# A graph network's message stage: one broadcast weighing for four, and two more normalizations on ScalarE

### What is the reference?

```python
x = _layernorm(x + gat(x, src, dst, ...))
em = concatenate([x[src], x[dst]], axis=-1)
em = relu(layer_norm(em @ msg_w + msg_b, msg_g, msg_beta))
em = em * edge_weights[:, None]
msgs = segment_sum(em, dst, num_segments=num_nodes)
messages = msgs / (counts + 1e-08) * valid
gate = sigmoid(x @ gate_w + gate_b)
h_new = relu(layer_norm(concatenate([x, messages], axis=-1) @ upd_w + upd_b, upd_g, upd_beta))
x = _layernorm(x + (gate * h_new + (1.0 - gate) * x))
```

### What does the change do?

The four weighings of a group (maximum with 0, times the edge's weight), each an instruction of 128 columns with one weight per partition, become one instruction of 512 columns that reads the four weights broadcast along the features. It stands ahead of the group's four additions, where the four stood between them. In the message stage alone, seven of a chunk's eight last normalizations are done on ScalarE and one on VectorE, where it was five and three.

```diff
-    OUT_SPLIT = 5
+    OUT_SPLIT, OUT_SPLIT_B = 5, 7
...
                     if chunk.back(3).on(CHUNKS):
-                        norm2.dve_apply(dve, chunk.back(3), 0, range(OUT_SPLIT, T))
+                        norm2.dve_apply(dve, chunk.back(3), 0, range(OUT_SPLIT_B, T))
...
-                        def weigh_message(t):
-                            V.tensor_scalar(z[:, t, :], z[:, t, :], 0.0, w_edge[:, bass.ds(old.n * QT + t, 1)],
-                                            ALU.max, ALU.mult).then_inc(s_w6, 1)
+                        w = w_edge[:, bass.ds(old.n * QT, QT)].rearrange("p (k a) -> p k a", a=1)
+                        V.scalar_tensor_tensor(out=z, in0=z, scalar=0.0, in1=w.to_broadcast([EP, QT, F]), op0=ALU.max,
+                                               op1=ALU.mult).then_inc(s_w6, 1)
...
-                            dve.wait_ge(s_w6, j + 1)
+                            dve.wait_ge(s_w6, old.n + 1)
...
-                        weigh_message(0)
                         for t in range(QT):
-                            if t + 1 < QT:
-                                weigh_message(t + 1)
                             add_message(t)
...
                     if chunk.back(3).on(CHUNKS):
-                        norm2.act_apply(act, chunk.back(3), 0, range(OUT_SPLIT))
+                        norm2.act_apply(act, chunk.back(3), 0, range(OUT_SPLIT_B))
```

### Where does the old version spend its time?

One profiled execution on the slowest core, in us unless ns is written; L12 is line 12 of the kernel. 1 busy time (PEld: TensorE's weight loads), 2 busy tenths in 40 slices (PEclk: granted clock), 3 DMA queues, 4 the chain that ended last, 5 costly groups with the idle time before them and its releaser, 6 DMA issues. The chain is left out here.

```text
span 2737.5 us, 37408 instructions
## 1 busy us (share of the span) xinstructions
PE 1510.3 (55%) x7126; PEld 1212.6 (44%) x7126; DVE 2095.9 (77%) x5882; ACT 1724.2 (63%) x7133; POOL 1578.0 (58%) x1313
## 2 busy tenths in 40 slices
PE   0088888888788810000003666666566666477775
PEld 0066676776677610000002444445444444366664
DVE  4368677677778689977762888887798888688887
ACT  0168677677777600266653777777777777577775
POOL 0177676677667644000006877776767775088887
PEclk9967555556555555555555666665766666677776
DMA  3334343343344300133335565555555554233332
GB/s 116 126 119 134 118 128 122 114 126 124 119 129 125 99 8 0 40 127 128 128 128 134 151 161 144 145 152 143 152 148 142 154 144 119 83 100 106 106 107 66
DMA packets 177869, 322.55 MB, mean 118 GB/s; under 512 B 67066, under 2 KB 74712, under 8 KB 177184
## 3 DMA queue, kind: packets, MB, share of 16 engines
q1 hardware_dynamic: 90484, 231.93, 23.8%
q0 software_dynamic: 87200, 88.94, 15.6%
HBM read 167.73 MB, written 128.18 MB: 108 GB/s over the span
## 5 line engine op out<-in xcount | busy, mean ns | idle before, releaser
L832 POOL DMA_INDIRECT arena<-in_x,idx x400 | 574.4, 1436 | 153.4 <-issue 106.6
L595 PE MATMUL bank<-ident,arena 128*128 128x128 f32 (+1 forms) x1184 | 241.7, 350 | 429.0 <-ACT arena L501 343.6
L625 PE MATMUL bank<-w_ut,arena 128*128 128x129 f32 (+1 forms) x1968 | 450.8, 365 | 0.0
L464 DVE BATCH_NORM_STATS2 norm_st<-arena 128x6 f32<-128x256 f32 (+1 forms) x1084 | 387.4, 418 | 47.3 <-DMA arena<-in_x 38.0
L534 ACT ACTIVATE arena<-arena,norm_nb,norm_r 128x128 f32<-128x128 f32 (+1 forms) x990 | 401.0, 481 | 15.3 <-DVE norm_nb L508 15.3
L611 ACT ACTIVATE arena<-bank 128x512 f32<-128x512 f32 (+1 forms) x296 | 169.7, 590 | 346.6 <-PE bank L595 284.8
L625 PEld LDWEIGHTS bank<-w_ut,arena 128*128 128x128 f32 (+1 forms) x1968 | 346.9, 249 | 78.3 <-issue 65.0
L595 PEld LDWEIGHTS bank<-ident,arena 128*128 128x128 f32 (+1 forms) x1184 | 180.5, 183 | 447.3 <-ACT arena L501 344.9
L1284 POOL DMA_INDIRECT edge_feat<-x_rows,idx x200 | 310.5, 1552 | 61.0 <-issue 60.1
L1511 POOL DMA_INDIRECT out_rows<-arena,idx x200 | 268.6, 1343 | 81.0 <-issue 75.5
L1284 POOL DMA_INDIRECT edge_feat<-g_rows,idx x200 | 251.1, 1256 | 92.9 <-POOL idx L1278 47.5
(11 more groups left out here) (239 smaller groups left out, 4038.3 us busy)
## 6 DMA issues: line engine op xcount, KB each, us to landing
out_rows<-arena SPq DMA_DIRECT2D x98, 512.0 KB
arena<-c_rows SPq DMA_DIRECT2D x50, 512.0 KB, 4.1
arena<-in_x POOLq DMA_DIRECT2D x50, 512.0 KB, 8.1
arena<-in_x SPq DMA_DIRECT2D x48, 512.0 KB
xs_rows<-arena SPq DMA_DIRECT2D x50, 250.0 KB
xd_rows<-arena SPq DMA_DIRECT2D x50, 250.0 KB
arena<-xd_rows SPq DMA_DIRECT2D x50, 250.0 KB
g_rows<-arena SPq DMA_DIRECT2D x50, 250.0 KB
```

Source lines behind the costliest of these rows:

```text
L464: ins = V.bn_stats(pair.rearrange("p k s -> p (k s)"), x_of(step.back(lag))[:, t:t + 2, :].rearrange("p k f -> p f k"))
L595: ins = nc.tensor.transpose(bank[self.t_banks[g]][:, t * p:(t + 1) * p], rows[:, t, :], ident[0:p, 0:p])
L625: ins = nc.tensor.matmul(self.h(it, t, self.width), self.xt[par][:, t * p:(t + 1) * p], self.wx[:, 0:self.width], start=False, stop=last a ...
L832: nc.gpsimd.indirect_dma_start(out=rows2[:, p2, k * F:(k + 1) * F], out_offset=None, in_=x, in_offset=bass.IndirectOffsetOnAxis(ap=idx2[:, ...
```

### What were the times without the change?

| | before |
|---|---|
| median of 3 runs | 2738.91 us (2735.14 to 2742.25) |
| the profiled execution's own time | 2739.11 us |
| its span | 2737.5 us |
| busy in the span: TensorE, VectorE, ScalarE, GpSimd | 1510.3, 2095.9, 1724.2, 1578.0 us |
| busy in 1600 to 1800 us: TensorE, VectorE, ScalarE, GpSimd | 123.43, 169.61, 152.29, 146.61 us |

### What happened to the run time?

New time over old: 1.0207, so slower.

The changed kernel takes 2796.13 us (median; 2789.5 to 2797.95) against 2740.58 us, four runs of each. The ratio estimated from the runs is 1.0207, with a 95% interval of 1.0175 to 1.0239 (the two medians alone give 1.0203). It is slower, as forecast, but by more than the range allowed: it was to end at 2786 us. A larger set of 21 runs of the kernel before, taken beside the experiments, has its median at 2744.32 us (2733.17 to 2752.22), which puts the loss at some 52 us.

What follows compares the result with a forecast made beforehand. The prediction took ScalarE and TensorE, waiting for each other in a ring, to set the message stage's step. Two normalizations added 50 x 0.81 = +40 us, less 4 us hidden after loop turns: 2775 us, range 2755 to 2786.

Steps and rivals of the forecast that it cites:

- The ring as what sets the step: Message stage: ScalarE and TensorE wait for each other and set the step of 17.65 us, though VectorE has the most work.
- VectorE's relief buys only waiting: Message stage: two normalizations of 0.35 us taken from VectorE, 0.70 us a step, only lengthen its wait of 1.06 us.
- VectorE set the step: Rival, message stage: VectorE sets the step after all, 50 x 0.70 us less, 2704 us; chance of faster 0.06.
- The weighing comes out even: VectorE, message stage: one instruction saves some of 1.16 us, but 0.19 us opens between additions; even or a little worse.
- The price of the normalizations: ScalarE, message stage: two more normalizations of 0.40 us inside its waiting loop with TensorE add 0.81 us a step.
- What may hide after loop turns: Message stage, steps after a program loop turn: VectorE is late, so ScalarE's longer work may hide in part; 4 us off.
- the sum: Message stage: 50 steps with a chunk in each, 50 x 0.81 = +40 us, less 4 us after loop turns.

### Why the direction was right and the size was not

**The main cause is the two normalizations moved to ScalarE.** ScalarE and TensorE hand work to each other in a ring: ScalarE copies the message transposes, TensorE does the message products and the next chunk's transposes, ScalarE copies those, and everything ScalarE then does up to its copy of the next message transposes delays that copy. TensorE's half of a step is the time from the start of ScalarE's second copy of message transposes to its first copy of the next chunk's transposes; ScalarE's half is the rest. With the two normalizations moved and the old weighing kept, the kernel took 2789.22 us, 1.78% over the kernel before, against 2.07% for the whole change (2796.13 us). In 49 steps of the message stage the whole change costs 48.0 us: 36.3 us in ScalarE's halves and 11.6 us in TensorE's.

**The ring as what sets the step: right.** With matmuls added that nobody needs, which brought TensorE's higher clock earlier in some steps, the changed kernel went from 2796.13 to 2765.85 us, with the same work on ScalarE and VectorE. Where the clock rose in time, TensorE's half fell to 3.46 us and the step to 16.47 us.

**VectorE's relief buys only waiting: right, but for a remainder.** With two of its normalizations simply left out, 0.70 us a step, the kernel took 2737.09 us against 2744.32 us: 7 us where 35 would have come if VectorE set the step. VectorE's wait for ScalarE's reciprocal roots in 600 us rose from 36.0 to 50.0 us. Of the 7 us, 3.2 were gained in the 49 steps, and the timelines place them in the six steps after a turn of the program loop, where VectorE is late; where the other 4 us were gained is not shown. VectorE is the busiest engine of the stage before, 676.67 us of 800 against ScalarE's 604.74 us. The Trainium skill, Perfetto Trace Analysis, section Identifying the Most-Contended Engine, would have the engine with the highest occupancy taken as the bottleneck and optimized first. The measurement differs and decides: relief of that engine was worth 0.29%.

**The weighing comes out even: right.** The new weighing alone gave 2746.34 us against 2744.32 us, with an interval of the ratio of 0.9994 to 1.0034. One instruction of 512 columns takes 692 ns where four of 128 took 1.16 us, but the four had filled the gaps between dependent additions: from the weighing's start to the last addition's end VectorE needed 2.71 us, and 2.43 us before.

**The price of the normalizations: nearly right.** It was put at 0.81 us a step; ScalarE's half went from 11.79 to 12.57 us, by 0.78 us, in the steps in which TensorE's clock was high at the start of that half.

**What may hide after loop turns: right.** Some 4 us were taken off for the steps after a turn of the program loop, where VectorE is late, and they are borne out. In those six steps ScalarE's half is 13.24 us before and 13.06 us after the change: the 0.78 us don't show at all, since it is VectorE that is late there and VectorE had less to do. Against 0.78 us more in each, that is 6 x (0.78 + 0.18) = 5.8 us less.

**The step that failed: the sum took TensorE's part of the ring to stay as long as it was.** It added ScalarE's work and nothing for TensorE. In the settled steps of the kernel before, TensorE's clock rises once a step, at the last message products, so that the transposes behind them (0.60 us for four) and the next ones run at the full 2.4 GHz, and it falls again later in the step. In the changed kernel it rises at a different place from one step to the next, often only after the transposes, and in some steps not at all: from 1669 to 1719 us it stands at 0.50 throughout, where the longest such stretch of the kernel before is 37 us. TensorE's half takes 5.8 to 6.1 us in 21 of the 49 steps, where it did in 6; it stays under 5.35 us in 9, where it did in 34. With the normalizations alone moved it took 5.8 to 6.1 us in 20 steps, with the new weighing alone in 8. The mean granted clock of the stage fell from 0.67 to 0.63. The forecast read the ring from a single step of the kernel before, and one at the lower clock: TensorE's half is 5.90 us there, where the settled steps have 5.27 us. Two steps side by side would have shown that this half isn't fixed. In a settled step of the kernel before, four transposes after a wait of 0.69 us took 0.66 us, and four of nearly the same size later in the step, after a wait of 2.58 us for ScalarE, took 1.10 us. The Trainium skill, TensorE: Matmul & The Clock Gate, section HAM oscillation — how this bites in real kernels, describes a loop whose waits for DMA between short bursts of matmuls let each burst start at the half clock. The trace agrees in part: bursts after waits start at the half clock here too, but not each of them, as the 0.66 us show.

With the terms as measured, the 49 steps come out:

```
two normalizations, 41 steps           41 x 0.78         +32.0 us
six steps after loop turns              6 x (13.06 - 13.24)   -1.1 us
first two steps (none moved in them)   28.13 - 28.57      -0.4 us
second dense copy late (low clock)     16 - 3 = 13 steps x 0.46   +6.0 us
TensorE's halves                       287.03 - 275.40   +11.6 us
sum                                                      +48.1 us
measured                               916.18 - 868.21   +48.0 us
```

The second dense copy is ScalarE's second copy of a chunk's transposes in a step, 0.46 us later where TensorE's clock is low at its transposes. It is late in 20 steps of the changed kernel and in 9 before; 4 and 6 of these lie after loop turns and are in that row. So the last two terms, which go with the clock and were left out of the forecast, cost some 18 us, against 36 us forecast in all. The stage's 48 us don't cover the whole difference of the medians, 52 to 56 us. Between the two profiled executions the rest lies ahead of these steps (7.9 us) and behind them (3.0 us); what lies ahead has the same code, and between executions the start of these steps moved by up to 8 us. No run here explains it. Why the clock rises later in the longer steps, or not at all, was not isolated either: the runs show that it does with the two normalizations moved, with either weighing, and what it costs.

### What carries over to other kernels?

Before moving work off the busiest engine, find the engines that wait for each other around the loop: here the busiest one waited for ScalarE in most steps, and work put on ScalarE cost its full length (0.78 us) in all but the steps after loop turns. Count what the move does to both halves of such a ring, as a longer step can cost TensorE its clock too, with the same matmuls. An instruction that replaces several short ones can be cheaper and still win nothing, where the short ones stood in gaps that a chain of dependent instructions leaves open.

### What did the runs show of the hardware that was not expected?

Seven matmuls a step whose results nobody uses, put where TensorE waits, made a kernel some 30 us faster: in the steps where they brought the full clock ahead of the message products, TensorE's half of the step took 3.46 to 3.54 us in place of 5.1 to 6.0 us outside the loop turns. They did so in 12 steps of 49 only. In the other direction, 0.78 us more work on ScalarE per step took the mean granted clock of the stage from 0.67 to 0.63, though TensorE had the same instructions to execute. It was 0.63 with either weighing, and 0.67 with the new weighing alone.
